# Token attention: the next batch's normalised rows are transposed in 32 x 32 blocks by VectorE and carried through DRAM

**Profiler page.** How to read it: one execution, slowest core, us unless ns; L and a number is a source line. 1 busy time by engine, 2 the same in 40 slices (tenths; PEclk the granted TensorE clock), 3 DMA queues, 4 the chain that set the end, 5 groups by cost and what they waited for, 6 DMA issues and landing times. The chain is left out here.

```text
span 1823.3 us, 35565 instructions
## 1 busy us (share of the span) xinstructions
PE 1675.9 (92%) x10639; PEld 1222.0 (67%) x10658; DVE 1368.6 (75%) x4454; ACT 1145.5 (63%) x3232; POOL 568.4 (31%) x866
## 2 busy tenths in 40 slices
PE   5799999999999999999998899999996767999787
PEld 4577777777777777666665576677764336887444
DVE  4578888888888888444142688888885988998786
ACT  2455555555555555422222688988996877885996
POOL 4622333222333221210000333333440503443454
PEclk9899999999999999999999899999998988999999
DMA  5976666666666666240000000000000000000011
GB/s 152 216 222 200 196 196 195 196 188 194 196 197 197 192 195 185 83 159 1 0 1 1 1 2 0 0 0 0 0 0 1 1 1 1 1 1 1 18 36 41
DMA packets 108513, 158.04 MB, mean 87 GB/s; under 512 B 13168, under 2 KB 89456, under 8 KB 108144
## 3 DMA queue, kind: packets, MB, share of 16 engines
q1 hardware_dynamic: 106864, 152.59, 27.9%
q0 software_dynamic: 1536, 4.20, 1.5%
HBM read 87.53 MB, written 69.21 MB: 86 GB/s over the span
## 5 line engine op out<-in xcount | busy, mean ns | idle before, releaser
L573 ACT ACTIVATE t_pr<-t_sm,t_nmx 128x256 f32<-128x256 f32 x512 | 253.3, 496 | 84.2 <-DVE t_nmx L418 84.2
L418 DVE CUSTOM_DVE_ANT_0 t_sm<-t_ring,t_mask 128x256 f32<-128x256 f32 x512 | 181.6, 421 | 118.4 <-PE t_ring L318 94.4
L296 PE MATMUL t_ring<-t_xT,t_wqk 128*128 128x256 f32 x1024 | 233.4, 381 | 0.8 <-ACT t_xT L590 0.8
L296 PEld LDWEIGHTS t_ring<-t_xT,t_wqk 128*128 128x128 f32 x1024 | 195.8, 191 | 27.7 <-ACT t_xT L590 1.1
L436 DVE TENSOR_SCALAR t_pr<-t_pr,t_rsu 128x256 f32<-128x256 f32 x512 | 159.6, 384 | 0.0
L582 ACT ACTIVATE t_at<-t_ring,t_bv 128x256 f32<-128x256 f32 x128 | 53.7, 471 | 166.3 <-PE t_ring L351 166.3
L1008 ACT ACTIVATE m_hid<-m_psH,m_bias 128x512 f32<-128x512 f32 x64 | 44.0, 687 | 175.5 <-PE m_psH L929 175.5
L448 DVE STREAM_TRANSPOSE t_st<-t_pr 128x1024 f32<-128x1024 f32 x124 | 146.5, 1218 | 0.0
L1756 ACT ACTIVATE r_pr<-r_sm,r_nmx 128x256 f32<-128x256 f32 x256 | 130.3, 509 | 14.6 <-DVE r_nmx L1630 14.6
L351 PE MATMUL t_ring<-t_pT,t_vs 128*64 128x256 f32 x1024 | 128.6, 393 | 11.6 <-DMA t_pT<-t_blocks 8.4
L318 PE MATMUL t_ring<-t_qk 64*128 64x256 f32 x1024 | 130.1, 394 | 4.4 <-DVE t_qk L426 2.3
(11 more groups left out here) (315 smaller groups left out, 3932.5 us busy)
## 6 DMA issues: line engine op xcount, KB each, us to landing
t_blocks<-t_st SPq DMA_DIRECT2D x496, 128.0 KB, 2.3
t_pT<-t_blocks SPq DMA_DIRECT2D x124, 512.0 KB, 4.2
out_dram<-b_res SPq DMA_DIRECT2D x16, 256.0 KB, 2.1
t_tokb<-in_tok_x_dram SPq DMA_DIRECT2D x16, 128.0 KB, 4.7
m_w<-in_mlp_W_dram SPq DMA_DIRECT2D x2, 1024.0 KB, 8.0
m_braw<-in_ter_w_dram SPq DMA_DIRECT2D x2, 1024.0 KB, 12.2
t_wqk<-in_tok_Wq_dram SPq DMA_DIRECT2D x4, 256.0 KB, 4.2
t_wqk<-in_tok_Wk_dram SPq DMA_DIRECT2D x4, 256.0 KB, 4.9
```

The source lines that it names most:

```text
L296: m = pe.matmul(out[:, i * T:(i + 1) * T], wqk[:, u, j, k, i * P:(i + 1) * P], xT[:, k, :], start=(k == 0), stop=(k == KB - 1))
L418: m = dve.tensor_tensor_reduce(sm[:, i, j, :], ps_in[:, t * T:(t + 1) * T], mask[:, par, t, :], -1.0, UNSET, ALU.add, ALU.min, nmx[:, i, j ...
L573: m = nc.scalar.activation(pr[:, par, i, j, :], sm[:, i, j, :], ACT.Exp, bias=nmx[:, i, j:j + 1], scale=-1.0, accum_out=su[:, par, i, j:j ...
```

**Timings so far.**

- time, median of 3 runs: 1822.65 us (1822.48 to 1822.66)
- profiled execution: its own time, its span: 1825.04 us, 1823.3 us
- busy share of the span: TensorE matmul 92%, VectorE 75%, ScalarE 63%, GpSimd 31%
- exponentials of the token attention, ScalarE, 512 of 128x256: 496 ns each
- 32 x 32 block transposes of the probabilities, VectorE, 124 of 128x1024: 1218 ns each
- stores of those blocks to DRAM, SyncE's queue, 128 KB each: 2.3 us from issue to landing (median)
- matmul and transposes of one batch in the trace: about 44 us of time (one batch's copy to `xT` begins at 428.0 us, the next one's at 472.0 us)

**Task.**

```python
x = emb[tokens] + pos_emb[jnp.arange(s)][None, :, :]
x = layer_norm(x, ln1_g, ln1_b)
Q = (x @ Wq + bq).reshape(b, s, N_HEADS, D_HEAD).transpose(0, 2, 1, 3)
K = (x @ Wk + bk).reshape(b, s, N_HEADS, D_HEAD).transpose(0, 2, 1, 3)
V = (x @ Wv + bv).reshape(b, s, N_HEADS, D_HEAD).transpose(0, 2, 1, 3)
logits = jnp.einsum('bnsd,bntd->bnst', Q, K) / math.sqrt(D_HEAD)
...
probs = jax.nn.softmax(logits, axis=-1)
attn = jnp.einsum('bnst,bntd->bnsd', probs, V)
attn = attn.transpose(0, 2, 1, 3).reshape(b, s, N_HEADS * D_HEAD)
attn_out = attn @ Wo + bo
x = x + layer_norm(attn_out, ln2_g, ln2_b)
```

**Patch.** TensorE transposes only the first batch's rows. For each later batch VectorE transposes `x1` in 32 x 32 blocks into `xst` (in step 2 of the batch before, after the masked scores); ScalarE's queue issues four stores of `xst` to DRAM at the end of that step and one load back into `xraw` in step 3, between the two groups of exponentials; and ScalarE copies `xraw` to `xT` in two instructions after the second group of exponentials and the copy of V. TensorE's first Q and K projection of the next batch waits for that copy. The PSUM bank that the transposes took is no longer booked for them.

```diff
             def qk_proj(b, u, turn, at_step, first):
-                settled("XT", b - 1)
+                if isinstance(b, int) and b == 0:
+                    settled("XT", -1)
+                need(pe, xt_ready, b)
...
                     scores(b, u)
-                    if last_step and not final:
-                        x_transposes(b + 1)
                     v_proj(b, u, first)
...
+            def x_blocks(b):
+
+                need(dve, x1_ready, b + 1)
+                carried(dve, d_passed)
+                need(dve, x_parted, 16 * QB * (b - 1))
+                dve.transpose(xst[:, :, :].rearrange("p j (k t a) -> p t k j a", k=KB, a=32),
+                              x1[:, :, :].rearrange("p t (k j b) -> p t k j b", k=KB, b=32)).then_inc(x_turned, 1)
...
                     masked(b, u, par, 1)
+                    if u == 2 and not final:
+                        x_blocks(b + 1)
...
-            def xt_evac(b):
-                ps_in, done = emptied("XT", b - 1)
-                if not isinstance(b, int) or b > 0:
-                    bank, n = booked("V%d" % (DOUBLES - 1), b - 1)
-                    need(act, full[bank], n)
+            def xt_evac():
+                ps_in, done = emptied("XT", -1)
                 nc.scalar.activation(xT[:, :, :].rearrange("p k t -> p (k t)"), ps_in[:, :], ACT.Copy).then_inc(done, 1)
+
+            def x_stores(b):
+
+                need(act, x_turned, b)
+                carried(act, a_passed)
+                for g in range(QB):
+                    nc.scalar.dma_start(xblocks[:, :, g, :].rearrange("j b c -> b j c"),
+                                        xst[g * 32:(g + 1) * 32, :, :]).then_inc(x_parted, 16)
+
+            def x_load(b):
+
+                need(act, x_parted, 16 * QB * b)
+                carried(act, a_passed)
+                nc.scalar.dma_start(xraw[:, :, :].rearrange("p g c -> p (g c)"),
+                                    xblocks.rearrange("j b g c -> (j b) (g c)")).then_inc(x_moved, 16)
+
+            def xt_copy(b):
+
+                bank, n = booked("V%d" % (DOUBLES - 1), b - 1)
+                need(act, full[bank], n)
+                carried(act, a_passed)
+                need(act, x_moved, 16 * b)
+                for k in range(KB):
+                    m = nc.scalar.activation(xT[:, k, :].rearrange("p (t g a) -> p t g a", t=NT, a=32),
+                                             xraw[:, :, k * NT * 32:(k + 1) * NT * 32].rearrange("p g (t a) -> p t g a", a=32),
+                                             ACT.Copy)
+                m.then_inc(xt_ready, 1)
...
                     exps(b, u, 0)
                     if last_step and not final:
-                        xt_evac(b + 1)
+                        x_load(b + 1)
                     exps(b, u, 1)
                     if final and last_step:
                         pt_evac(0, b, u)
                     v_evac(b, u)
+                    if last_step and not final:
+                        xt_copy(b + 1)
                     if not last_step:
                         k_evac(u + 1, b, u)
+                        if u == 2 and not final:
+                            x_stores(b + 1)
```

More of the change, by code:

```diff
@@ L97, in bookings @@
                     continue
+            elif name == "XT":
+                if turn != -1:
+                    continue
             elif turn == -1 and not ahead or turn == B and not behind or turn == 0 and behind or turn == B - 1 and ahead:
@@ L101, in bookings @@
             places[name, turn] = bank, used[bank]
-    return places, [sum(1 for name, bank in ROOMS if bank == i and name[:2] not in PE_TURNED) for i in range(ROOM)]
+    return places, [sum(1 for name, bank in ROOMS if bank == i and name != "XT" and name[:2] not in PE_TURNED) for i in range(ROOM)]
 BOOKED, PER_BATCH = bookings()
@@ L149, in token_attention @@
         xT = sb("xT", [P, KB, T], F32)
+        xst = sb("xst", [P, QB, KB * NT * 32], F32)
+        xraw = sb("xraw", [P, QB, KB * NT * 32], F32)
+        xblocks = nc.dram_tensor("t_xblocks", (QB, 32, QB, KB * NT * 32), F32, kind="Internal").ap()
         qk = sb("qk", [P, 2, 2, T], F32)
@@ L179, in token_attention @@
         d_prep, d_tail, pads_ready, p_prep, p_tail = (s_(n) for n in ("d_prep", "d_tail", "pads_ready", "p_prep", "p_tail"))
+        x_turned, x_parted, x_moved, xt_ready = (s_(n) for n in ("x_turned", "x_parted", "x_moved", "xt_ready"))
         row_loaded = [s_(f"row_loaded{i}") for i in range(2)]
@@ L184, in token_attention @@
         blocks = nc.dram_tensor("t_blocks", (2, 2, QB, 32, QB, NT * P), F32, kind="Internal").ap()
-        d_passed, p_passed = s_("d_passed"), s_("p_passed")
+        d_passed, p_passed, a_passed = s_("d_passed"), s_("p_passed"), s_("a_passed")
         seam1, seam2 = s_("p_eps1"), s_("p_eps2")
@@ L625, in batch @@
                     v_evac(b, u)
+                    if last_step and not final:
+                        xt_copy(b + 1)
                     if not last_step:
                         k_evac(u + 1, b, u)
+                        if u == 2 and not final:
+                            x_stores(b + 1)
                     elif not final:
                         k_evac(0, b, u)
-            xt_evac(0)
+            xt_evac()
             act.wait_ge(first_loaded, FIRST_LOADED)
```

**Outcome.** New time over old: 1.0408, so slower.

The changed kernel takes 1897.01 us (median of 4 runs, 1895.27 to 1902.47) against 1822.66 us before: 1.0408 times as long, 95% interval 1.0383 to 1.0433, or 74.4 us more. The profiled execution took 1896.22 us, its span is 1894.4 us.

A forecast was written before the change was run, and what follows sets the result against it. The prediction took TensorE to bound the token attention. Each of 15 batches would start its projection 2.6 us later, transposes' removal included, plus 0.3 us for the load: 43 us slower, 1866 us, range 1847 to 1886.

The forecast's parts named there:

- TensorE has no slack in this stage, and the transposes are worth 7 us: Token attention, 90 to 790 us: TensorE's matmuls busy 696.00 us; four transposes removed, 0.49 us in each of 15 batches.
- The copy to `xT` moves behind ScalarE's second exponentials and its copy of V, so TensorE waits: End of each batch: copies end at about 432.0 us, TensorE starts the next projection near 432.1, 2.6 us later than before.
- 2.6 us for the new place in ScalarE's list: Start of the next batch's Q and K projection: 2.6 us later with the copy behind exponentials and V copy, transposes gone.
- 0.3 us for the landing of the load: Added to each batch's delay for the load, issued at about 428 to 428.6 us and having until 431.0 to land.
- The load takes 2.5 to 3.5 us: Load back into xraw in step 3: estimated at 2.5 to 3.5 us, as one of twice its size takes 4.2 us.
- The sum: 15 waits of 2.9 us, and nothing else: Whole kernel: 15 batches times 2.9 us make 43 us slower, 1866 us.
- The four stores and VectorE's block transpose cost nothing: Stores have slack while ScalarE waits for TensorE, end of step 2; VectorE's transpose, about 0.6 us, fits its idle time.

**Why the prediction was wrong.**

It forecast 1866 us with 1886 as the upper bound, and 1897.01 us was measured: slower, as forecast, but by 74.4 us in place of 43.

- **TensorE has no slack in this stage, and the transposes are worth 7 us.** Right in the first half: from the second batch on, the later start of the projection after `xT` and its longer run, 2.89 + 1.87 us a batch, are the whole of the 4.76 us by which a batch grew. With `xT` copied at the old place from blocks on chip, and all the added work kept, the kernel took 1820.85 against 1822.61 us before; some 2 us of the 7 showed in the total and about 0.35 of 0.49 us from batch to batch, so this small gain was put too high.
- **The copy to `xT` moves behind ScalarE's second exponentials and its copy of V, so TensorE waits.** Right, and this is the main cause. With the copy at the new place but no wait for the load, the kernel took 1850.52 us, 29.7 us more than with the same copy at the old place. The forecast of a start 2.9 us later in each batch was met, 2.89 us on average over 13 batches, but by luck. It was put together from 2.6 us for the new place in ScalarE's list and 0.3 us for the landing of the load. In the kernel without the wait for the load the projection started 7.37 us after the scores, where it had been 5.88 us: 1.5 us later, and the landing added the other 1.4 us. The place cost less because ScalarE was through with the copy of V 6.70 us after the scores began, where 7.4 us had been assumed: the issue of the load did not take the 0.60 us of the old copy. The two new copies also took 0.72 and not 1.0 us.
- **The load takes 2.5 to 3.5 us.** Wrong in size: 5.1 us. Alone it took 2.7 us; in the change it is issued between two 512 KB loads from SyncE's queue, 1.1 us after the first, and shares the DMA engines with them. The total hardly felt this, since another assumption was off the other way: the load was issued 2.97 us after the scores began, where 4.4 to 5.0 had been assumed.
- **The sum: 15 waits of 2.9 us, and nothing else.** This is the step that failed. The sum of 15 x 2.9 us had no term for the matmuls behind the wait: without a reason, it let them take the time that they took before, 3.62 us. They took 5.45 us on average over 15 batches, because the clock is lower behind most of the waits. In one batch the granted clock, 1.00 before and during the idle stretch of 3.45 us, is 0.68 in the projection after it, which takes 5.41 us. Over the kernel these matmuls were busy 27.5 us longer (260.9 against 233.4 us), and 43 + 27.5 = 70.5 us is near the 74.4 us between the medians and the 71.1 us between the two profiled spans. With seven useless matmuls in front of the wait, so that TensorE hardly idles, their records lasted 380 ns again and the kernel took 1867.37 us, 29.6 us less.
- **The four stores and VectorE's block transpose cost nothing.** Borne out: with both kept and only the wait gone, the time was within 0.2% of before.

The main cause of the 74.4 us is thus TensorE's wait for a late `xT`, 53.7 us by the profile, and the lower clock behind 12 of the 15 waits, 27.5 us; against them stand the removed transposes, at most 7.4 us, and other waits of TensorE that became shorter.

**What to carry to other kernels.**

Work taken off the busiest engine pays only if its result still comes before that engine asks for it: here four transposes, 0.49 us together, were traded for a chain that ended about 3.2 us too late in each batch. Where TensorE is the limit, price an added wait as its length plus a slower start after it, and look in the trace at the clock behind every wait and not behind one alone. Here it held behind all waits of 1.72 us in one kernel, while behind the longer waits of the change it fell 12 times out of 15: it fell after one of 2.53 us and held after one of 3.77 us. A transfer on another engine's queue is to be priced beside what is in flight when it is issued, not by its size alone: the same 256 KB load took 2.7 us alone and 5.1 us with other transfers in flight.

**What the runs showed of the hardware that was not expected.**

ScalarE's queue issued the load while activations ahead of it in program order had not yet begun: in the change the issue lies at 415.53 us, and the last two of the four exponentials ahead of it begin at 415.74 and 416.24 us. With the load moved behind the second group it was issued at 433.08 us, and three of that group's exponentials begin later, at 433.39, 433.88 and 434.38 us. In these traces a DMA issue in ScalarE's program therefore came earlier than its place in the list suggests.
